# Sums of scaled copies by adding DMA transfers in a selective scan with attention

## What was changed

States 1 to 8: ScalarE scales all four row tiles, and the sum into yside is a DMA transfer that GpSimd issues with an add on arrival, in place of the sum on GpSimd; tile 0 of state 1 goes straight to yside, so the first transfer carries three tiles. VectorE does not read these states; at step 13 it adds tile 0 of yside to y once (fold). States 0 and 9 to 14 stay as they were. Within a GpSimd step the issue stands ahead of B times u. The product of the heads with the expert weights for tile 1 (mix_heads) moves from step 15 to step 0 of the next iteration, behind the sum of state 14. The buffer of ones now lies in a part of outt, to make room.

```diff
@@ -124,7 +124,10 @@
 
 
 OFF = list(range(NS - 1))
-READ_ORDER = [(n, k) for n in range(NS) for k in range(2) if k == 0 or n not in OFF]
+BY_DMA = list(range(1, 9))
+BY_POOL = [n for n in OFF if n not in BY_DMA]
+FOLD_AT = 13
+READ_ORDER = [(n, 0) for n in BY_POOL] + [(NS - 1, k) for k in range(2)]
 READS = len(READ_ORDER)
 SCALES = len(OFF)
 
@@ -137,6 +140,13 @@
 def scaled(b, n):
 
     return b * SCALES - (SCALES if n < 0 else 0) + sum(1 for state in OFF if state <= n % NS)
+
+
+def added(b, n):
+
+    if n % NS in BY_DMA:
+        return 16 * (b * len(BY_DMA) + BY_DMA.index(n) + 1)
+    return b * len(BY_POOL) - (len(BY_POOL) if n < 0 else 0) + BY_POOL.index(n % NS) + 1
 
 
 def step(steps, name, b):
...
-        ytmp = sb("ytmp", [P, 2, T - 1, D])
-        yside = sb("yside", [P, T - 1, D])
+        ytmp = sb("ytmp", [P, 2, T, D])
+        yside = sb("yside", [P, T, D])
...
@@ -470,14 +482,20 @@
 
             def add_c(i, n):
 
-                wait(pool, scaled_c, scaled(i, n))
+                pool.wait_ge(scaled_c, scaled(i, n))
                 if n == 0:
 
                     wait(pool, read_out, i * READS)
+                elif n - 1 in BY_DMA:
+                    pool.wait_ge(landed_c, added(i, n - 1))
                 else:
-                    wait(pool, added_c, scaled(i, n) - 1)
-                g.tensor_tensor(yside[:], y_next[:, 1:4, :] if n == 0 else yside[:], ytmp[:, n % 2],
-                                ALU.add).then_inc(added_c, 1)
+                    pool.wait_ge(added_c, added(i, n - 1))
+                if n in BY_DMA:
+                    first = 1 if n == BY_DMA[0] else 0
+                    g.dma_start(yside[:, first:T, :], ytmp[:, n % 2, first:T, :], accum_op=ALU.add).then_inc(landed_c, 16)
+                else:
+                    g.tensor_tensor(yside[:, 1:T, :], (y_next if n == 0 else yside)[:, 1:T, :], ytmp[:, n % 2, 1:T, :],
+                                    ALU.add).then_inc(added_c, 1)
 
             def mix_heads(i, b, t):
 
@@ -496,12 +514,16 @@
                 for n in range(NS):
                     if "scan" in before and n == 0:
                         add_c(i - 1, NS - 2)
+                    if "output" in on and n == 0:
+                        mix_heads(i - 1, i - 3, 1)
                     if "scan" in on:
                         if n == 0:
                             wait(pool, u_moved, (i + 1) * 16)
+                        if n - 2 in BY_DMA:
+                            add_c(i, n - 2)
                         if n + 2 < NS:
                             b_times_u(i, n + 2, u)
-                        if n - 2 in OFF:
+                        if n - 2 in BY_POOL:
                             add_c(i, n - 2)
                     if "output" in on and n in MIX_AT:
                         mix_heads(i, i - 3, MIX_AT[n])
@@ -539,10 +561,9 @@
                         if "attend" in before:
                             wait_filled(pool, i - 1, "rw")
                         g.tensor_tensor(rwn[:], rwb[:], over_experts(rinv[:]), ALU.mult).then_inc(rwn_done, 1)
-                    if "attend" in on and n in (14, 15):
-                        if n == 14:
-                            wait_read(pool, i, "pv")
-                        mix_heads(i, i - 2, n - 14)
+                    if "attend" in on and n == 14:
+                        wait_read(pool, i, "pv")
+                        mix_heads(i, i - 2, 0)
 
             iterations(pool, one)
 
@@ -578,12 +599,18 @@
                 if n == 2:
                     act.wait_ge(c_moved, (i + 1) * 16)
 
-                wait(act, added_c, i * SCALES + max(n - 1, 0))
-                for t in (2, 3, 1):
-                    if t == 1:
+                if n - 2 in BY_DMA:
+                    act.wait_ge(landed_c, added(i, n - 2))
+                elif i > 0 or n > 1:
+                    act.wait_ge(added_c, added(i, n - 2 if n > 1 else (-2, -3)[n]))
+                if n == BY_DMA[0]:
+                    wait(act, y_folded, i)
+                for t in (2, 3, 0, 1) if n in BY_DMA else (2, 3, 1):
+                    if t == 1 and n not in BY_DMA:
 
                         act.wait_ge(read_out, read_by_vector(i, n, 0))
-                    ins = a.activation(ytmp[:, n % 2, t - 1, :], hT[t // 2][:, t % 2 * D:(t % 2 + 1) * D], ACT.Copy,
+                    dst = yside[:, 0, :] if t == 0 and n == BY_DMA[0] else ytmp[:, n % 2, t, :]
+                    ins = a.activation(dst, hT[t // 2][:, t % 2 * D:(t % 2 + 1) * D], ACT.Copy,
                                        scale=(c_next if n < 2 else ccur)[:, t, n:n + 1])
                 ins.then_inc(scaled_c, 1)
 
@@ -875,20 +902,28 @@
                     dve.wait_ge(c_moved, (i + 1) * 16)
                 if n > 0 and k == 0:
 
-                    dve.wait_ge(read_out, read_by_vector(i, n - 1, k))
+                    dve.wait_ge(read_out, read_by_vector(i, n, k) - 1)
+                if n == FOLD_AT:
+                    dve.wait_ge(y_folded, i + 1)
                 if n == NS - 1 and (not isinstance(i, int) or i > 0):
 
                     dve.wait_ge(act_proj, step(ACT_PROJ, "xh", i - 1))
                     dve.wait_ge(x2b_moved, i * 16)
                 if n == NS - 1:
 
-                    dve.wait_ge(added_c, (i + 1) * SCALES)
+                    dve.wait_ge(added_c, added(i, NS - 2))
                 for t in (2 * k, 2 * k + 1) if n == NS - 1 else (0,):
-                    start = yside[:, t - 1, :] if t > 0 else y_next[:, 0, :] if n == 0 else y[:]
+                    start = yside[:, t, :] if t > 0 else y_next[:, 0, :] if n == 0 else y[:]
                     ins = w.scalar_tensor_tensor(out=x2a[:, t, :] if n == NS - 1 else y[:], in0=hT[k][:, (t % 2) * D:(t % 2 + 1) * D],
                                                  scalar=(c_next if n < 2 else ccur)[:, t, n:n + 1], in1=start,
                                                  op0=ALU.mult, op1=ALU.add)
                 ins.then_inc(read_out, 1)
+
+            def fold(i):
+
+                dve.wait_ge(landed_c, added(i, BY_DMA[-1]))
+                dve.wait_ge(read_out, read_by_vector(i, FOLD_AT - 1, 0))
+                w.tensor_tensor(y[:], y[:], yside[:, 0, :], ALU.add).then_inc(y_folded, 1)
 
             def combine(i, e):
 
@@ -1000,7 +1035,7 @@
                     reads = "scan" in (on if n >= 1 else before)
                     if "scan" in on:
                         scan(i, n, 0)
-                    if reads:
+                    if reads and m not in BY_DMA:
                         readout(j, m, 0)
                     if "scan" in on:
                         scan(i, n, 1)
@@ -1063,6 +1098,8 @@
                             combine(i, e)
                     if n == 13 and -1 <= i < NB - 2:
                         input_stats(i + 2)
+                    if "scan" in on and n == FOLD_AT:
+                        fold(i)
 
             iterations(dve, one)
 
@@ -1090,7 +1127,7 @@
 
                     if (n - 1) % NS in OFF:
                         wait(pe, scaled_c, scaled(i, n - 1))
-                    if k == 0 or (n - 1) % NS not in OFF:
+                    if ((n - 1) % NS, k) in READ_ORDER:
                         wait(pe, read_out, read_by_vector(i, n - 1, k))
                     for t in (2 * k, 2 * k + 1):
                         for half in range(CH):
```

More of the change, by code:

```diff
@@ L161, in scan_attention_kernel @@
         causal = sb("causal", [P, P], BF16)
-        ones = sb("ones", [P, P])
         restart = sb("restart", [P, T, NE])
@@ L240, in scan_attention_kernel @@
         outt = sb("outt", [P, T, D])
+        ones = outt[:, 0, 0:P]
         abar = [bank(f"abar{half}") for half in range(CH)]
@@ L267, in scan_attention_kernel @@
         read_out = sem("read_out")
-        scaled_c, added_c = sem("scaled_c"), sem("added_c")
+        scaled_c, added_c, landed_c = sem("scaled_c"), sem("added_c"), sem("landed_c")
+        y_folded = sem("y_folded")
         act_proj = sem("act_proj")
@@ L447, in _ @@
             g.memset(causal[:], 0.0).then_inc(pool_const, 1)
-            g.memset(ones[:], 1.0).then_inc(pool_const, 1)
+            g.memset(ones, 1.0).then_inc(pool_const, 1)
             g.memset(dtl[:], 1.0).then_inc(pool_const, 1)
@@ L1077, in _ @@
             for k in range(CH):
-                ins = m.matmul(mb[0][:, 0:NE], ones[:], simsq[:, k, :], start=k == 0, stop=k == CH - 1)
+                ins = m.matmul(mb[0][:, 0:NE], ones, simsq[:, k, :], start=k == 0, stop=k == CH - 1)
             ins.then_inc(pe_const, 1)
```

## The computation

```python
def _L0_attn_ref(x, A_log, D_param, W_x, W_dt, b_dt):
    xp = einsum('bld,kd->blk', x, W_x)
    dt_lowrank, B_params, C_params = xp[..., :64], xp[..., 64:80], xp[..., 80:]
    dt = softplus(einsum('blr,dr->bld', dt_lowrank, W_dt) + b_dt)
    A = -exp(A_log)
    def step(h, inp):
        x_t, dt_t, B_t, C_t = inp
        h = exp(dt_t[:, :, None] * A) * h + dt_t[:, :, None] * B_t[:, None, :] * x_t[:, :, None]
        return (h, einsum('bdn,bn->bd', h, C_t))
    y = scan(step, h0, ...)
    return y + x * D_param

def _L0_ffn_ref(...):
    rw = gating(hidden_states)                     # softmax over the chosen experts
    q, k, v = [einsum('bte,bted->btd', rw, einsum('btc,ecd->bted', hidden_states, p)) for p in (q_proj, k_proj, v_proj)]
    attn = causal_softmax(q @ k.T * scale) @ v
    mixed = attn[:, :, None, :] * rw[..., None]
    return einsum('bted,edc->btc', mixed, o_proj)

x = x + _L0_attn_ref(layernorm(x), ...)
x = x + _L0_ffn_ref(layernorm(x), ...)
```

## Baseline

| what | us |
|---|---|
| time, median of 3 | 1510.6 |
| the profiled execution, time | 1520.26 |
| its span | 1518.5 |
| TensorE busy in the span | 1285.2 (85%) |
| VectorE busy | 1274.9 (84%) |
| GpSimd busy | 1294.0 (85%) |
| ScalarE busy | 894.8 (59%) |

### Profiler output for the unedited kernel

The page is one execution under the profiler, slowest core; times in us unless marked ns, Lnnn a source line. Parts: engine busy times, 40 slices in busy tenths (PEclk is TensorE's granted clock), DMA queues, the critical chain, the costliest instruction groups (busy, mean ns, idle before and its releaser), DMA issues.

```text
span 1518.5 us, 29770 instructions
## 1 busy us (share of the span) xinstructions
PE 1285.2 (85%) x10740; PEld 1111.1 (73%) x10740; DVE 1274.9 (84%) x2807; ACT 894.8 (59%) x1918; POOL 1294.0 (85%) x638
## 2 busy tenths in 40 slices
PE   2455969899897989899898989989798989989996
PEld 1334858878786878878787877878687887878884
DVE  3868998989898998989898998989899898989540
ACT  2666657575756657575765758565675757564201
POOL 2999989989998999989898999989899998987022
PEclk9556979999999999999999999999999999999997
DMA  4231313234160613415160433416051431512132
GB/s 162 98 141 56 144 40 131 81 123 131 44 210 32 178 45 147 108 64 190 43 210 3 164 90 125 129 43 211 29 166 60 152 102 70 171 43 57 44 79 76
DMA packets 75093, 159.03 MB, mean 105 GB/s; under 512 B 7425, under 2 KB 57794, under 8 KB 66498
## 3 DMA queue, kind: packets, MB, share of 16 engines
q1 hardware_dynamic: 74946, 157.12, 32.2%
HBM read 113.58 MB, written 9.44 MB: 81 GB/s over the span
## 4 chain that ended last, share of the span: by engine, by line
PE 33%; DVE 27%; issue 17%; POOL 14%; ACT 5%; DMA 3%; SPq 0%; DVEq 0%; POOLq 0%; ACTq 0%
PE mb L1111 14%; DVE h L864 11%; POOL yside L479 8%; PE mb L1130 6%; PE hT L1098 5%; POOL v L468 5%; DVE acc L908 4%; ACT ytmp L586 2%; PE mb L1120 2%; PE mb L1139 2%; DVE y L888 2%; DMA late<-rw_rows 2%; PE mb L1213 2%; POOL mixT L491 2%; DVE qkv L908 1%
## 5 line engine op out<-in xcount | busy, mean ns | idle before, releaser
L864 DVE TENSOR_TENSOR_SCAN h<-abar,v 128x512 f32<-128x512 f32 x512 | 619.6, 1211 | 10.2 <-POOL v L468 8.6
L572 ACT ACTIVATE abar<-dt,negA 128x512 f32<-128x512 f32 x480 | 333.2, 694 | 361.9 <-DVE h L864 361.7
L468 POOL TENSOR_TENSOR v<-u,bb 128x1024 f32<-128x1024 f32 x224 | 528.1, 2362 | 5.6 <-DMA u<-u_next 5.5
L1111 PE MATMUL mb<-whi,xhi 128*128 128x192 f16 x2048 | 506.9, 248 | 3.0 <-DVE outt L1024 1.4
L1111 PE MATMUL mb<-wlo,xhi 128*128 128x192 f16 x2048 | 506.6, 247 | 0.0
L1111 PE MATMUL mb<-whi,xlo 128*128 128x192 f16 x2048 | 506.5, 247 | 0.0
L479 POOL TENSOR_TENSOR yside<-yside,ytmp 128x768 f32<-128x768 f32 x224 | 413.4, 1845 | 86.3 <-ACT ytmp L586 85.6
L1098 PE MATMUL hT<-ident,h 128*128 128x128 f32 x2048 | 288.1, 287 | 137.2 <-ACT ytmp L586 72.4
L1098 PEld LDWEIGHTS hT<-ident,h 128*128 128x128 f32 x2048 | 240.9, 148 | 172.4 <-DVE h L864 139.0
L908 DVE SCALAR_TENSOR_TENSOR acc<-mb,rws,acc 128x192 f32<-128x192 f32 x896 | 312.5, 406 | 40.4 <-PE mb L1111 38.2
L1130 PE MATMUL mb<-wo,mixT 128*128 128x256 f32 x1024 | 256.7, 411 | 45.4 <-DVE outt L1024 39.7
(11 more groups left out here) (134 smaller groups left out, 1256.8 us busy)
## 6 DMA issues: line engine op xcount, KB each, us to landing
bb<-b_rows SPq DMA_DIRECT2D x64, 1024.0 KB, 8.5
late<-rw_rows SPq DMA_DIRECT2D x64, 512.0 KB, 7.5
xt<-x_dram SPq DMA_DIRECT2D x16, 512.0 KB, 5.8
dt<-dt_next SPq DMA_DIRECT2D x16, 512.0 KB, 6.9
u<-u_next SPq DMA_DIRECT2D x16, 512.0 KB, 7.5
late<-x2a SPq DMA_DIRECT2D x16, 512.0 KB, 2.9
late<-late SPq DMA_DIRECT2D x16, 512.0 KB, 3.8
out_dram<-outt SPq DMA_DIRECT2D x16, 512.0 KB, 3.0
```

The costliest lines, as they stand in the source:

```text
L468: g.tensor_tensor(v[:, n % 4], src[:], bb[:, n, :].unsqueeze(1).broadcast_to([P, CH, L]), ALU.mult).then_inc(v_done, 1)
L572: a.activation(abar[half][:], src[:, half, :], ACT.Exp, scale=negA[:, half, n:n + 1]).then_inc(abar_done, 1)
L864: w.tensor_tensor_scan(h[:, n % 2, half, :], abar[half][:], v[:, n % 4, half, :], 0.0, ALU.mult, ALU.add).then_inc(scan_done, 1)
L1111: ins = m.matmul(dst, s[:, xs, c, t * P:(t + 1) * P], wt[:, c, e * QKV:(e + 1) * QKV], start=j == 0, stop=j == len(parts) - 1)
```

## A guess before measuring

VectorE was taken to bound the first third of each sequence, TensorE the rest; two us saved times 16 sequences is 32 us, 1510.6 - 32 = 1479 us, with 1440 to 1545 us in 8 of 10 cases.

## On the chip

The kernel now needs 4.2% more time.

The kernel became slower: 1580.3 us in the median of 4 runs (1577.07 to 1583.56), beside 1514.3 us before it on the same footing (1509.29 to 1518.14). The ratio is 1.0415, with a 95% interval of 1.0383 to 1.0447 (the two medians alone divide to 1.0436). The profiled execution has a span of 1576.7 us in place of 1518.5, 58.2 us more.

What follows compares the result with a forecast made beforehand.

Steps and rivals of the forecast that it cites:

- The failed step: Chain of sums: an adding transfer lands in 4 to 5 us, just under the mean step of 5.0 us.
- the strongest way to slower: Adds of states 5 to 8 beside spreads of B: TensorE waits 4 us a sequence, about 1543 us; slower 0.28.
- The gain in the first third: First third of each sequence, VectorE-bound: 1.4 us from three readouts plus 0.6 us of waits between scans, times 16: 32 us.
- The fold: One added operation per sequence on VectorE, put at about 0.4 us.
- The dependent chain of adds: Rival in the held-spread experiment: eight dependent adds of 4.6 to 5.0 us each cost; time stays 1575 to 1585 us.
- The mix of tile 1: Rival in the put-back experiment: the moved mix costs; 10 us or more come back, 1570 us or less.

## Afterwards

### Why the prediction was wrong

The prediction was 1479 us, faster by 2%: eight GpSimd sums and eight VectorE readouts per sequence would go, of which VectorE's first third would give about 2 us per sequence, and the adding transfers would land in time. The kernel took 1580.3 us, slower by 4.15%.

In this part a step is the work on one state, timed from VectorE's first scan of it to the first scan of the next; sequences and states count from 0. A spread is one of the four transfers of 1 MB that copy B of the next sequence to all partitions.

**The main cause: one add of eight collided with another transfer.** State 8's adding transfer was issued at the moment at which the spreads begin. In seven of sequences 1 to 14 the first spread reached the DMA engines ahead of it. The add then landed in 9.4 to 12.4 us in place of 5.5 to 6.9; ScalarE waited for its buffer, TensorE's transposes for ScalarE, the scan for its decay, and the step of state 12 took 10.4 to 15.4 us in place of 6.1. That is 50 us in seven steps. With state 8 alone given back to GpSimd and VectorE, the kernel took 1519.6 us, a ratio of 1.0005 to the kernel before in place of 1.0415. With the spread held until the add had landed, the long steps vanished as well (6.1 to 6.3 us from sequence 2 to 14), though other transfers then came late and the kernel took 1559.4 us.

The Trainium skill, page "DMA: Bandwidth & Descriptors", section "Queues, rings and completion order", says that each DMA engine takes its queues in turn and drains a whole packet of one, made of several descriptors, before it switches. The profile's own packets of a spread are 8 KB each, 128 for 16 engines. In one of the seven sequences no packet of the add ran from 353.4 to 357 us, while 109 of the other queue did. So the engines did not switch after each of the profile's packets; the trace agrees with the page if eight of these, a spread's share of one engine, are one packet of the page, which no run here shows.

**The failed step.** The prediction named this very collision, "the adds of states 5 to 8 run beside the spreads of B", and put it down as the strongest way to slower, with 4 us a sequence and 1543 us. It took the likeliest case to be that a landing of "4 to 5 us, just under the mean step of 5.0 us" is in time, and the collision stands at nothing in the 1479 us, with 0.28 for slower. That step failed: the add of state 8 landed in 9.4 to 12.4 us in seven sequences. The landing was sized rightly, 4.6 to 4.9 us in the median, but for a transfer that has the engines for itself. A landing that uses up the step leaves nothing for a transfer of 1 MB in front, and the profile of before showed those spreads landing in 9.3 us. Of the four adds named only state 8's collided with the spreads; those of states 5 to 7 landed in 6.0 us at most. The 64 us that the prediction put on the collision are near the 50 measured partly by luck: it was some 7 us in each of seven sequences, not 4 in all sixteen.

The collision is not all. With it gone, in the kernel with seven adds, the time was 1519.6 us, that of before and not 1479: the gain came, and new costs that the prediction had at nothing, or at 0.4 us, ate it. They follow.

**The gain in the first third came, less of it from where it was sought.** VectorE's dropped readouts and the waits between its scans were put at 2 us a sequence. The steps of states 2 to 5 in sequences 2 to 15 gained 11.2 us, 0.8 us a sequence: steps 2, 4 and 5 gained 0.4 us each, close to a readout of 0.46 us, and step 3 lost 0.4. Another 24.8 us, 1.8 us a sequence, came at step 6, nearly all of it with TensorE's clock (last section), which was not foreseen. In sum that is 2.6 us, near the term's size by luck: less than half of it came from VectorE.

**The fold was mis-sized.** The fold, the one sum on VectorE that adds tile 0 of states 1 to 8 to y, was put at about 0.4 us. It took 1.56 us in the median:

```profile
L926 DVE TENSOR_TENSOR y<-y,yside x16: 410/1557/2547, 109.4 to 1447.5; 128x256 f32<-128x256 f32 x16
```

It adds two tensors that both lie in SBUF. In 13 of 16 sequences it ended 0.28 us after the GpSimd operation that was under way at its start; it took 0.41 us in the two in which none was, or one that was about to end. The timeline of VectorE and GpSimd around one fold:

```profile
819.84 2.32 DVE L926 TENSOR_TENSOR y<-y,yside 128x256 f32<-128x256 f32 x1
...
819.52 2.36 POOL L480 TENSOR_TENSOR v<-u_next,bb 128x1024 f32<-128x1024 f32 x1
```

GpSimd's operation ends at 819.52 + 2.36 = 821.88, the fold at 822.16. The Trainium skill, page "SBUF — State Buffer", section "SBUF: two separate sides", says that VectorE with two inputs in SBUF and a GpSimd operation that reads SBUF lock each other out of a shared pair of ports for a whole instruction, the first come first; the trace of the fold agrees (an exception is in the last section). The step of state 13 grew by 17.5 us over 14 sequences. With states 1 to 7 by transfers and the fold's sum left out the kernel took 1504.8 us, a ratio of 0.9918, in place of 1.0005 with the fold. So with seven adds and no collision the change stood at nothing because the fold's step (18 us), the first two sequences (13 us) and steps 7 to 11 (7 us) ate the 38 us that steps 0 to 6 gained. Of these three only the fold was tested by a run. In the first two sequences the longest new wait, 8.5 us, is one of VectorE that the last section shows; why steps 7 to 11 became longer is open.

**The rivals.** The dependent chain of adds as such was not the cause: with a chain of seven the loss was gone, and with all eight and the spread held the long steps were gone but for one. That one is in the last sequence, which has no spread and in which steps of 3.9 us are shorter than a landing: the step of state 12 took 10.5 us there, 10.7 with the change alone and 6.1 before. The mix of tile 1, moved behind the last sum, was not the cause: put back, the kernel took 1577.8 us.

### What to carry to other kernels

A transfer put in place of an operation in a chain must be priced with the queue that it meets at its own time of issue, not with its median: look in the trace for what else the DMA engines are given within a microsecond of it, and try the change without the one transfer that meets it. Taking 111 us of work from GpSimd did not make the kernel faster here, while a small new operation on VectorE waited for its neighbour: an add on VectorE with both inputs in SBUF should be costed with the GpSimd operation that runs beside it. When a stall vanishes and the time hardly falls, compare the steps: with the spread held, the loss had moved to what stood behind the spread in the same queue.

### What the runs showed of the hardware

A wait of VectorE beside GpSimd can last longer than one GpSimd operation. In sequence 0 VectorE's split of the weights, with both inputs in SBUF, took 12.45 us where the same instruction took 3.95 us before the change. The timeline of VectorE, and of GpSimd in that time, after the change:

```profile
72.68 12.45 DVE L824 SCALAR_TENSOR_TENSOR wlo<-late,wmax,whi 128x1536 f16<-128x1536 f32 x1 [0.27 <-ACT whi L669]
```

```profile
72.44 0.88 POOL L495 DMA_DIRECT2D yside<-ytmp  x1 [1.78 <-DMA yside<-ytmp]
73.05 2.66 POOL L480 TENSOR_TENSOR v<-u,bb 128x1024 f32<-128x1024 f32 x1
75.37 2.63 POOL L541 TENSOR_TENSOR y_next<-norm,dskip 128x1024 f32<-128x1024 f32 x1
77.66 1.18 POOL L495 DMA_DIRECT2D yside<-ytmp  x1
78.27 2.94 POOL L480 TENSOR_TENSOR v<-u,bb 128x1024 f32<-128x1024 f32 x1
80.57 2.93 POOL L544 TENSOR_TENSOR y_next<-y_next,xt 128x1024 f32<-128x1024 f32 x1
```

VectorE ends at 85.13 us, 1.63 us after the last of four GpSimd multiplications and additions in a row, though it began 0.37 us ahead of the first. Before the change GpSimd's operations also stood in a row, but VectorE came in after the first:

```profile
70.92 3.95 DVE L797 SCALAR_TENSOR_TENSOR wlo<-late,wmax,whi 128x1536 f16<-128x1536 f32 x1
...
70.91 2.34 POOL L468 TENSOR_TENSOR v<-u,bb 128x1024 f32<-128x1024 f32 x1
73.22 3.31 POOL L479 TENSOR_TENSOR yside<-yside,ytmp 128x768 f32<-128x768 f32 x1
```

There VectorE ends at 74.87 us, 1.62 us after GpSimd's first operation, and it is GpSimd's sum that takes 3.31 us in place of 1.85. So after the change the order of arrival did not decide, by these records, as it did for the fold. Why VectorE came in only after the fourth operation is open; no run isolated it.

TensorE's clock gave part of the gain. The output projection of the fourth row tile stands just ahead of the scan of state 6 (step 6). Before the change TensorE had waited 3.02 us in front of it in the sequence shown, and its 16 matrix products ran at a lower granted clock, 5.41 us in all; in ten of the thirteen iterations that scan sequences 3 to 15 they took 5.25 to 6.78 us, and 3.72 in the others. After the change TensorE waited 1.82 us in front of them, and they took 3.72 us in all thirteen. Windows around it before, and then after:

```profile
739.00:744.00 5.00, 3.52 (x9) 2.81 (x10) 3.33 (x8) 5.00 (x12) 4.23 (x3) 0.67 0.01 3
```

```profile
774.00:779.00 5.00, 3.54 (x16) 3.10 (x17) 4.43 (x9) 4.99 (x11) 3.16 (x3) 1.00 0.57 107
```

Of the two levels of 1.2 and 2.4 GHz the mean granted was 0.67 of full speed in the first window and 1.00 in the second. That this is what shortened step 6 is read from the traces: before the change step 6 took 9.3 to 10.8 us in the ten sequences with slow products and 7.8 in the three with 3.72 us, and after it 7.6 in all thirteen, so some 23 us of the 24.8 go with the clock. With seven adds one sequence had 5.41 us again, behind a wait of 2.15 us, and its step 6 took 9.3. The wait alone does not decide it: before the change it was 3.02 us in all thirteen. No run changed the clock by itself.

A GpSimd issue of an adding transfer took 0.88 us in the median, half of the 1.85 us sum that it replaced.
